# A ring of nine slots for the upper image halves, with whole rows of 1024 bytes in every transfer

**Profiler page.** The page is one execution under the profiler, slowest core; times in us unless marked ns, Lnnn a source line. Parts: engine busy times, 40 slices in busy tenths (PEclk is TensorE's granted clock), DMA queues, the critical chain, the costliest instruction groups (busy, mean ns, idle before and its releaser), DMA issues. The chain is left out here.

```text
span 1181.6 us, 29582 instructions
## 1 busy us (share of the span) xinstructions
PE 989.4 (84%) x12310; PEld 703.0 (59%) x12310; DVE 840.4 (71%) x1939; ACT 529.4 (45%) x933; POOL 543.5 (46%) x508
## 2 busy tenths in 40 slices
PE   3588979799897979989798998879889797988956
PEld 0236738476574846657384765738567474856746
DVE  5668595776858678696867878586775968778541
ACT  2245363543636354463635446363543726344341
POOL 3555271734627163372716346271642817254271
PEclk9669999999999999999999999999999999999878
DMA  9929299596997969799896979979597996979093
GB/s 326 338 86 272 83 260 286 147 282 189 298 255 207 290 186 273 216 291 264 224 272 186 280 227 295 243 210 286 160 288 212 269 283 179 285 205 286 2 288 75
DMA packets 396580, 274.76 MB, mean 233 GB/s; under 512 B 130912, under 2 KB 396064, under 8 KB 396192
## 3 DMA queue, kind: packets, MB, share of 16 engines
q1 hardware_dynamic: 394432, 271.92, 83.4%
q0 software_dynamic: 1056, 0.54, 0.3%
q10 hardware_dynamic: 960, 0.41, 0.1%
HBM read 137.02 MB, written 134.75 MB: 230 GB/s over the span
## 5 line engine op out<-in xcount | busy, mean ns | idle before, releaser
L358 PE MATMUL bank<-wconv,gn 128*128 128x192 f16 (+2 forms) x5904 | 425.3, 233 | 6.9 <-DVE gn L794 4.9
L358 PEld LDWEIGHTS bank<-wconv,gn 128*128 128x128 f16 x5904 | 402.8, 100 | 36.9 <-issue 28.8
L826 DVE BATCH_NORM_STATS2 stats<-img 128x6 f32<-128x512 f32 x512 | 309.5, 678 | 26.9 <-DMA img<-in_x_dram 26.9
L713 POOL TENSOR_TENSOR img<-img,half 128x512 f32<-128x512 f32 x192 | 238.9, 1272 | 194.6 <-ACT half L640 193.6
L961 DVE TENSOR_TENSOR img<-bank,img 128x512 f32<-128x512 f32 x320 | 201.3, 683 | 91.0 <-PE bank L493 90.7
L640 ACT ACTIVATE half<-bank 128x512 f32<-128x512 f32 x192 | 107.7, 596 | 186.7 <-PE bank L493 184.9
L780 DVE SCALAR_TENSOR_TENSOR img<-bank,nu,img 128x512 f32<-128x512 f32 x144 | 97.4, 694 | 124.6 <-PE bank L358 122.9
L691 POOL TENSOR_TENSOR gn<-half,gn 128x512 f16<-128x512 f32 x144 | 150.2, 1043 | 75.9 <-ACT gn L570 75.6
L493 PE MATMUL bank<-shared,et 32*128 32x512 f32 x1024 | 148.2, 660 | 42.8 <-DVE img L961 40.8
L395 PE MATMUL bank<-img,cf 128*32 128x512 f32 x1024 | 138.0, 661 | 52.1 <-DMA img<-in_x_dram 34.6
L697 POOL TENSOR_TENSOR erow<-erow,ecol 32x260 f32<-32x260 f32 x16 | 10.9, 680 | 303.1 <-ACT ecol L578 303.1
(11 more groups left out here) (114 smaller groups left out, 800.5 us busy)
## 6 DMA issues: line engine op xcount, KB each, us to landing
img<-in_x_dram SPq DMA_DIRECT2D x72, 1024.0 KB, 11.3
out_dram<-img SPq DMA_DIRECT2D x64, 1024.0 KB, 9.4
out_dram<-img SPq DMA_DIRECT2D x64, 520.0 KB, 6.5
out_dram<-img SPq DMA_DIRECT2D x64, 504.0 KB, 9.1
img<-in_x_dram SPq DMA_DIRECT2D x56, 520.0 KB, 4.9
img<-in_x_dram SPq DMA_DIRECT2D x56, 504.0 KB, 7.2
img<-in_mix_dram SPq DMA_DIRECT2D x2, 1024.0 KB, 6.7
halo<-img POOLq DMA_DIRECT2D x32, 16.5 KB, 4.5
```

Of the source, the lines that this page charges most:

```text
L358: last = nc.tensor.matmul(conv_ps(u)[:, at:at + (hi - lo) * C], gn[:, gh, j, 2 - a:2 - a + P], wconv[:, wh, a, lo * C:hi * C], start=(j == ...
L713: nc.gpsimd.tensor_tensor(part, part, half[:, copied % 3, :], ALU.add).then_inc(x1_pool, 1)
L826: last = nc.vector.bn_stats(stats[:, c, :], img[k][:, :, c, :])
```

**Old kernel.**

| | before |
|---|---|
| median of 3 runs | 1188.81 us |
| profiled execution | 1183.38 us (span 1181.6 us) |
| granted TensorE clock, mean | 0.946 |
| TensorE matmuls busy | 989.4 us (84%) |
| VectorE busy | 840.4 us (71%) |
| ScalarE busy | 529.4 us (45%) |
| GpSimd busy | 543.5 us (46%) |
| SyncE's DMA queue | 394432 packets, 271.92 MB, 83.4% of 16 engines |
| packets under 512 bytes | 130912 of 396580 |

**Computes.**

```python
# _gn(v): 16 groups of 2 channels, (v - mean) / sqrt(var + 1e-5)
def _L0_conv_ref(x, w_real, w_imag):          # keeps 16 x 16 modes
    weight = w_real + 1j * w_imag
    x_ft = jnp.fft.fft2(x, axes=(-2, -1))
    x_sub = x_ft[:, :, :m1, :m2]
    out_sub = jnp.einsum('bimn,iomn->bomn', x_sub, weight[:, :, :m1, :m2])
    out_ft = jnp.zeros((B, Cout, H, W), dtype=x_ft.dtype)
    out_ft = out_ft.at[:, :, :m1, :m2].add(out_sub)
    return jnp.fft.ifft2(out_ft, axes=(-2, -1)).real

def _L1_conv_ref(x, weight, bias, stride, padding):   # 3 x 3, by a transform of 512 x 512
    fft_H = 2 ** int(np.ceil(np.log2(H + K - 1)))
    fft_W = 2 ** int(np.ceil(np.log2(W + K - 1)))
    px = jnp.pad(x, ((0, 0), (0, 0), (0, fft_H - H), (0, fft_W - W)))
    fx = jnp.fft.fft2(px, norm='ortho')
    pw = jnp.pad(weight, ((0, 0), (0, 0), (0, fft_H - K), (0, fft_W - K)))
    wf = jnp.fft.fft2(pw, norm='ortho')
    fout = jnp.einsum('bihw,oihw->bohw', fx, wf)
    sp = jnp.fft.ifft2(fout, norm='ortho').real
    out = sp[:, :, sh:sh + out_h, sw:sw + out_w]      # cut from the middle
    return out + bias[None, :, None, None]

x = x + _L0_conv_ref(_gn(x), L0_conv_w_real, L0_conv_w_imag)
x = x + _L1_conv_ref(_gn(x), L1_conv_weight, L1_conv_bias, 1, 1)
```

**Change tried.** All images lie in one tensor of 17 slots of 1 MB (16 before). The four lower quarters of a sample have fixed slots, 0 to 3 or 13 to 16 by parity; the upper quarters of all samples go round a ring of nine slots, 4 to 12. Every quarter moves as one transfer with whole rows. The first upper quarter (q = 3) of sample n + 1 has a free slot and is loaded before the convolution of sample n - 1 has ended; the other three each take the slot that the quarter stored before them leaves. No part of the upper half is stored before the ninth convolution sum. Where a sample's upper quarters wrap round the ring (6 of 16 samples), the sum of the convolution and the copy of the halo rows are each split in two. The halo lies beside `erow` on other partitions, `junk` lies in `stats`, `sel` is narrower. Once, at the start, the low halves of the mixing weights are subtracted in eight instructions instead of two.

```diff
-        img = [sb(f"img{k}", [P, 2, C, W], f32) for k in range(2)]
+        img = sb("img", [P, 17, 8, W], f32)
...
-        sel = sb("sel", [32, 2 * P], f32)
+        sel = sb("sel", [32, P + 1], f32)
-        wraw = img[1][:, 0].rearrange("p c w -> p (c w)")[:, 0:2 * 2048].rearrange("p (r f) -> p r f", r=2)
+        def slot(n, t, q):
+            return 13 * (n % 2) + q if t == 1 else 4 + (q - 3 - 4 * n) % 9
+        def lower(n):
+            return img[:, slot(n, 1, 0):slot(n, 1, 0) + 4].rearrange("p q c w -> p (q c) w")
+        def upper_runs(n):
+            cuts = [0] + [q for q in range(1, 4) if slot(n, 0, q) != slot(n, 0, q - 1) + 1] + [4]
+            return [(8 * q0, 8 * q1, img[:, slot(n, 0, q0):slot(n, 0, q0) + q1 - q0].rearrange("p q c w -> p (q c) w"))
+                    for q0, q1 in zip(cuts, cuts[1:])]
+        def both(n, q):
+            a, b = sorted(slot(n, t, q) for t in range(2))
+            return img[:, a:b + 1:b - a]
+        def piece(n, t, q):
+            return img[:, slot(n, t, q)]
+        wraw = img[:, slot(1, 0, 0):slot(1, 0, 0) + 2].rearrange("p s c w -> p s (c w)")
...
-        FIRST_LOAD, NEXT_LOAD = 32, 48
+        HALO_IN = [32 * sum(len(upper_runs(i)) for i in range(n)) for n in range(samples + 1)]
...
                 sp.dma_start(wraw[:, ri, :], w_mix[:, ri, :]).then_inc(weights_in, 16)
             sp.dma_start(wide, w_tap).then_inc(taps_in, 16)
             sp.dma_start(nu[:, BIAS_CD:BIAS_CD + 1], bias_p).then_inc(taps_in, 16)
-            def fetch(b, k, t, q):
-                sp.dma_start(img[k][:, t, 8 * q:8 * q + 8, :], xr[b, t, q]).then_inc(loaded[k][q], 16)
+            def fetch(n, t, q):
+                sp.dma_start(piece(n, t, q), xr[n, t, q]).then_inc(loaded[n % 2][q], 16)
             for q in QS:
                 for t in range(2):
-                    fetch(0, 0, t, q)
+                    fetch(0, t, q)
             for q in QS:
-                fetch(1, 1, 1, q)
+                fetch(1, 1, q)
+            for q in QS[0:2]:
+                fetch(1, 0, q)
             sp.wait_ge(weights_done, 1)
-            for q in QS:
-                fetch(1, 1, 0, q)
-            def turn_over(n, k, load):
-                def send(q, w0, w1, done):
-                    sp.dma_start(outr[n - 1, 0, q, :, :, w0:w1], img[1 - k][:, 0, 8 * q:8 * q + 8, w0:w1]).then_inc(done, 16)
-                def fetch_part(q, w0, w1):
-                    sp.dma_start(img[1 - k][:, 0, 8 * q:8 * q + 8, w0:w1], xr[n + 1, 0, q, :, :, w0:w1])\
-                        .then_inc(loaded[1 - k][q], 16)
+            for q in QS[2:4]:
+                fetch(1, 0, q)
+            def turn_over(n, load):
                 sp.wait_ge(x1_dve, N_DVE * (n - 1) + dve_done(4))
                 sp.wait_ge(x1_pool, N_ACT * (n - 1) + act_done(4))
+                if n == samples:
+                    sp.wait_ge(halo_in, HALO_IN[n])
                 for q in QS:
-                    sp.dma_start(outr[n - 1, 1, q], img[1 - k][:, 1, 8 * q:8 * q + 8, :]).then_inc(low_stored[q], 16)
+                    sp.dma_start(outr[n - 1, 1, q], piece(n - 1, 1, q)).then_inc(low_stored[q], 16)
                 if n > 1:
                     sp.wait_ge(edge_stored, 16 * (n - 1))
                 for i in range(2):
-                    sp.dma_start(erow[:, i, :], img[1 - k][i:i + 1, 1, :, 0:OUTW]).then_inc(erow_in, 16)
+                    sp.dma_start(erow[:, i, :], lower(n - 1)[i:i + 1, :, 0:OUTW]).then_inc(erow_in, 16)
+                if load:
+                    if n > 1:
+                        sp.wait_ge(high_stored[0], 16 * (n - 1))
+                    fetch(n + 1, 0, 3)
                 sp.wait_ge(x1_dve, N_DVE * n)
                 sp.wait_ge(x1_pool, N_ACT * n)
-                for q in QS:
-                    send(q, OUTW, W, right_stored[q])
                 if load:
-                    sp.wait_ge(halo_in, 32 * n)
-                    for q in QS:
-                        sp.wait_ge(right_stored[q], 16 * n)
-                        fetch_part(q, OUTW, W)
                     sp.wait_ge(packed_first, 2 * n)
                     sp.wait_ge(packed, 7 * n)
                     sp.wait_ge(erow_in, 32 * n)
                     for q in QS:
                         sp.wait_ge(low_stored[q], 16 * n)
-                        fetch(n + 1, 1 - k, 1, q)
+                        fetch(n + 1, 1, q)
                 sp.wait_ge(conv_added, 9 * n)
-                send(QS[0], 0, OUTW, left_stored[QS[0]])
-                for i, q in enumerate(QS):
+                if load:
+                    sp.wait_ge(halo_in, HALO_IN[n])
+                sp.dma_start(outr[n - 1, 0, 3], piece(n - 1, 0, 3)).then_inc(high_stored[3], 16)
+                for q in QS[1:4]:
+                    sp.dma_start(outr[n - 1, 0, q], piece(n - 1, 0, q)).then_inc(high_stored[q], 16)
                     if load:
-                        sp.wait_ge(left_stored[q], 16 * n)
-                        fetch_part(q, 0, OUTW)
-                    for to in QS[1:3] if i == 0 else QS[3:4] if i == 1 else ():
-                        send(to, 0, OUTW, left_stored[to])
+                        sp.wait_ge(high_stored[q + 1], 16 * n)
+                        fetch(n + 1, 0, q)
                 sp.wait_ge(edge_added, n)
                 sp.dma_start(out[n - 1, :, CUT:OUTW, 0:OUTW], erow[:, :, :]).then_inc(edge_stored, 16)
             for n in range(1, samples + 1):
-                turn_over(n, n % 2, n < LAST)
+                turn_over(n, n < LAST)
             for q in range(4):
                 sp.wait_ge(low_stored[q], 16 * samples)
-                sp.wait_ge(right_stored[q], 16 * samples)
-                sp.wait_ge(left_stored[q], 16 * samples)
+                sp.wait_ge(high_stored[q], 16 * samples)
             sp.wait_ge(edge_stored, 16 * samples)
         @block.tensor
...
-                    pe.wait_ge(loaded[k][q], FIRST_LOAD + NEXT_LOAD * use)
+                    pe.wait_ge(loaded[k][q], 32 * use + 32)
-                                img[k][:, t, 8 * q + j:8 * q + j + 5:4, :], start=(t == 0), stop=(t == 1))
+                                img[:, slot(n, t, q), j:j + 5:4, :], start=(t == 0), stop=(t == 1))
...
-                    last = nc.gpsimd.tensor_tensor(wmix[:, 1, ri].rearrange("p n o -> p (n o)"), wraw[:, ri],
-                                                   wmix[:, 0, ri].rearrange("p n o -> p (n o)"), ALU.subtract)
+                    for m in range(0, M, 4):
+                        last = nc.gpsimd.tensor_tensor(wmix[:, 1, ri, m:m + 4], wraw[:, ri, P * m:P * m + 4 * P]
+                                                       .rearrange("p (n o) -> p n o", o=P), wmix[:, 0, ri, m:m + 4], ALU.subtract)
...
-                    pool.dma_start(halo[:, r, :], img[k][P - 2 + r:P - 1 + r, 0, :, COL0:W]).then_inc(halo_in, 16)
+                    for c0, c1, upper in upper_runs(n):
+                        pool.dma_start(halo[c0:c1, r, :], upper[P - 2 + r:P - 1 + r, :, COL0:W]).then_inc(halo_in, 16)
...
-                x1 = img[k][:, 0, :, 16 * u:16 * u + w]
-                nc.vector.scalar_tensor_tensor(x1, ps, col(nu, BETA), x1, ALU.mult, ALU.add).then_inc(conv_added, 1)
+                for c0, c1, upper in upper_runs(n):
+                    x1 = upper[:, :, 16 * u:16 * u + w]
+                    last = nc.vector.scalar_tensor_tensor(x1, ps[:, c0:c1], col(nu, BETA), x1, ALU.mult, ALU.add)
+                last.then_inc(conv_added, 1)
-                dve.wait_ge(halo_in, 32 * n + 32)
+                dve.wait_ge(halo_in, HALO_IN[n + 1])
```

**Outcome.** New time over old: 0.9737, so faster.

The changed kernel takes 1159.11 us (median of 4 runs, 1156.93 to 1163.78); the kernel before, run beside it, took 1190.92 us (1185.98 to 1196.42). The ratio is 0.9737, with a 95% interval of 0.9682 to 0.9792: faster by 2.6%. Run again in a second job it gave 0.974 (0.9681 to 0.9799). The profiled execution took 1156.93 us with a span of 1155.1 us, 26.5 us less than the span before, at a mean granted clock of 0.954 against 0.946.

A forecast was written before the change was run, and what follows sets the result against it. The bound was the first third of each sample's turn, where TensorE waits for upper halves. About 28 us of waits and 4 us of low clock, less 5 and about 5, net 21 on 1188.8: 1168 us, between 1150 and 1189.

The forecast's parts named there:

- Where the limit was seen: First third of each sample's turn: TensorE waits 34.6 us in 18 load waits, VectorE's statistics 26.9 us in 16.
- The arrivals: After the convolution's end at 563.7, about 7 MB at 360 GB/s: second quarter near 575, third near 581, last near 587.
- The size of the waits removed: TensorE's waits for loads of upper quarters: about 28 of the 34.6 us go.
- The clock: Matmuls on arriving upper quarters, slowed after load waits: some 4 us at the low clock go.
- The price at the end: After the last sum, 4 MB instead of 2 MB of stores follow: 5 us come back.
- The split of the sum: Ring's wrap splits the convolution's sum in 6 of 16 samples: 54 extra instructions, about half exposed, about 5 us back.
- The eight steps: Low halves of the mixing weights, subtracted at the start in eight instructions: change nothing.
- The lower quarters: The late loads of the lower quarters become earlier, which is worth nothing.
- The sum: All terms over the whole kernel: net 21 us faster, on 1188.8 us.
- The rival: Alternating stores and loads stay at some 250 GB/s, every turn waits a microsecond longer: 1203 us; slower given 0.11.

**Why the prediction was right, and which terms were off.**

**Main cause.** The kernel became faster by 2.6% because the second and third upper quarter of the next sample arrive earlier after the ninth convolution sum: TensorE's waits for loads fell from 34.6 to 13.2 us, and the matmuls that read the quarters, some of which had run at the low clock after such a wait, from 138.0 to 130.2 us. That took both halves of the change. With the first upper quarter no longer loaded ahead into the spare slot, rows still whole, the kernel took 1240.15 us, 4.6% more than before the change. With the slot kept and all upper quarters in rows of 520 and 504 bytes it took 1255.63 us, 6.0% more. With both it takes 1159.11 us. The slot takes one of four loads out of the burst of stores and loads that follows the ninth sum. The whole rows bring that burst from 249 to 326 GB/s, so that TensorE starts the second quarter 13.2 us and the third 18.8 us after the first store instead of 14.3 and 22.2 in the turns looked at. In the kernel before it was 15.4 and 20.8 us, as there the right parts moved early and about 4 MB followed the sum; whether a spare slot would do as well with that order was not tried.

**Where the limit was seen.** The forecast read it as the load waits of the first third of a turn. Right: in the 14 middle turns TensorE is idle 20.3 us less and busy 7.6 us less, 27.9 us in all, and its load waits there fell from 33.8 to 10.6 us.

**The arrivals.** The forecast had 7 MB follow the ninth sum where 4 MB did, and still put the second quarter 11 us and the third 17 us after it. TensorE found the second without waiting at 13.2, and the third at 18.8 us with a wait of 1.39 us: about 1.5 us late on the third, at 326 GB/s instead of the 360 assumed. Nine of the 14 turns still wait 0.8 to 1.9 us for the third. The last quarter, put at 23 us after the ninth sum, was there when VectorE came to it, as forecast.

**The size of the waits removed** was too high. The forecast took away 28 us of TensorE's 34.6 us of load waits; 21.4 went. It also left out a wait that grew: TensorE's transposes of the convolution's input waited 4.9 us for GpSimd's copies and now wait 18.8, 13.9 us more.

```profile
PE bank L390 <- POOL pk L686: 18.8, 28, 2.9
```

Most of it is a price of the change itself. Where a sample's upper quarters wrap round the ring, GpSimd issues the copy of the halo rows in four pieces instead of two, 2.0 us instead of 1.0, right ahead of the first of its copies. Of the 18.8 us 12.4 lie in the six turns that store such a sample, 1.9 to 2.6 us each, against 0.3 at most in the other turns in the middle. In the five of them in the middle the second quarter begins about a microsecond later, 14.1 or 14.2 us after the first store instead of 12.9 to 13.3, and the third then has arrived. The forecast named this splitting only for VectorE's sum.

**The clock** was put at 4 us of matmuls at its low level, half of what came: TensorE's busy time fell by 7.7 us over the span, at a mean granted clock of 0.954 against 0.946. It lies in the matmuls that read the arriving quarters, 138.0 us before and 130.2 after:

```profile
L395 PE MATMUL bank<-img,cf 128*32 128x512 f32 x1024 | 138.0, 661 | 52.1 <-DMA img<-in_x_dram 34.6
```

The same term runs the other way without the slot and with short upper rows: after waits of 4 to 5 us the sixteen matmuls of a quarter took 3.64 us instead of 1.92, nearly the ratio of 2.4 to 1.2 GHz, and busy time rose to 1016.7 and 1013.1 us. The Trainium skill ("TensorE: Matmul & The Clock Gate", Part 1) says that the gate knows only two rates. The trace agrees as far as it goes: these matmuls take 592 ns at the least and 1063 at the most, and no stretch shown here has a granted clock under 0.50.

**The price at the end** was right in kind and size: 5 us forecast for 4 MB of stores instead of 2 after the last sum. The last sum ends 10.6 us before the end of the span in the old kernel and 14.6 in the new one, 4.0 us more; over the whole stretch from the last but one turn's stores on it was 2.4 us.

**The split of the sum** was put at 54 instructions, about half exposed, 5 us. Splitting it in the ten other samples too, 90 instructions, added 0.9% or about 11 us by the ratios and 5.0 us by the two profiles; for 54 that is 3 to 7 us. The size holds, the reason does not show: with 11.5 us more work on VectorE, TensorE was idle 175.0 us instead of 173.5, and the 5.0 us were convolution matmuls at the low clock. Why the clock was lower is open. The price of the wrap that the trace does show is TensorE's wait for GpSimd above, which the forecast did not have; so far as its 5 us come near the real price, that is luck.

**The eight steps** of the weights' low halves were forecast to change nothing. GpSimd took 8.96 us for them instead of 8.09, and the first sample's mode mixing, which waits for them, began at 49.4 instead of 52.1 us: held.

**The lower quarters.** The forecast put their earlier arrival at nothing. That held for the arrival, not for the rows they move in. With the lower quarters alone in short rows the kernel took 1167.66 us, 1.3% above the changed kernel, though only 3.8 us of load waits came back, 3.3 of them in the first sample. What that kernel lost is mostly clock: the same convolution matmuls took 433.1 instead of 424.9 us. Why the clock fell more often is open.

**The sum** was 21 us (its terms, 28 and 4 less 5 and 5, add up to 22); the two profiled spans differ by 26.5 and the medians by 31.8 us, so the 21 us lay on the low side and the range of 1150 to 1189 us held. That it came so close is in part luck: the load waits were put too high by 6.6 us and the 13.9 us of GpSimd's copies were missing, while the clock gave 3.7 us more than forecast, the end cost less, and other waits of TensorE shrank that no term had, the largest two from 11.9 to 7.4 and from 6.6 to 2.0 us. The profiled execution of the kernel before, 1183.38 us, was quicker than its later median of 1190.92, and how the last 5 us divide no profile shows.

**The rival** (alternating stores and loads at 250 GB/s, 1203 us) did not come true: the burst ran at 326 GB/s. The 250 GB/s was called the rate of the old kernel, which over the 20 us from its first store on ran at 199. The forecast had also set loads of 504 byte pieces, 174 GB/s, against 1024 byte rows, 383 GB/s, but the latter were mostly stores of the lower half, so the pair compares directions as well as lengths; with the upper loads alone short the burst still ran at 310 GB/s. The rival's mechanism is real, though. With the upper quarters in short rows the burst ran at 249 GB/s and the kernel took 1255.63 us.

**What to carry to other kernels.**

Look for the short stretch in which a buffer turns over and add up its bytes, its rate and its first need, not the DMA engines' mean share: the same number of short packets cost 8.9% inside this burst and 1.3% outside it. A slot more than the double buffer needs pays where it takes the first load out of that stretch. When a transfer wait goes, look at what ended second before counting the whole wait as gain, and look on every engine for what the new layout splits: here a halo copy in four pieces held up GpSimd's next copies and through them TensorE.

**What the runs showed of the hardware.**

Rows of 520 and 504 bytes moved at 249 GB/s where rows of 1024 bytes moved at 326 GB/s, in the same order of stores and loads with the DMA engines full. With only the loads short it was 310 GB/s: most of the fall of the rate, and three quarters of the loss in time, came once the stores were short too. The Trainium skill ("DMA: Bandwidth & Descriptors", Specifications) puts the smallest transfer for full rate at 512 bytes, with a read-modify-write below it. The fall of the rate agrees with that; 520 byte rows lie above the limit and were always moved together with those of 504, so no run here shows the limit itself.

The same section states some 358 GB/s as the HBM limit of one core, a stack's rate divided by two cores. In the changed kernel a stretch with the last upper load and the lower stores went beyond that, at 387 GB/s:

```profile
571.00:575.00 4.00, 4.00 (x56) 3.36 (x58) 4.00 (x8) 2.87 (x5) 2.84 (x4) 1.00 1.10 387
```

Here the measurement decides: 387 GB/s over 4 us, with one core of the chip at work.
